# Where the transforms of the third weight set stand, and when the feed-forward loads are requested

## What was changed

The first sixteen folds rotate over eight PSUM banks instead of three. The second and third block of x are loaded in eight pieces instead of four, and set 1 runs three pieces behind set 0 in the first block. The eight folds of set 2 move from the third and fourth block's ends and gaps to the start and the second piece of the third block, with the loads of set 3 behind them. The output product's tile (1, 0) goes before (0, 3). The feed-forward weight chunks 14 and 15 and the bias are requested when the last tile's first quarter of the output product is done, and the residual tiles after the second, instead of after the fourth. Tile 0 of the feed-forward part takes all 16 chunks at once, and `lora_turn(1)` stands before `ffn_norm(0)`.

```diff
+    t_bones = l_const[1].start(sp, BONES[:, :], bones_d.ap())   # was behind the first block of x
-    NPART = [8, 4, 4, 4]
+    NPART = [8, 8, 8, 4]
+    FIRST_FOLDS = [4, 5, 6, 7, 0, 1, 2, 3, 4, 5, 6, 7, 4, 5, 6, 7]
     FOLD = [4, 5, 6]
+    def fold_bank():
+        n = nfold[0]
+        return FIRST_FOLDS[n] if n < 16 else FOLD[n % 3]
...
     for b in range(4):
         i0, i1 = 2 * b, 2 * b + 1
         n = NPART[b]
-        strips = []
-        if b == 3:
-            strips = [(lambda g=g: fold_w(("w", 2, 1), g)) for g in range(4)]
+        lag = 3 if b == 0 else 1
         if b >= 1:
             evacuate(i0 - 1)
             square(i0 - 1)
-        part(i0, 0)
-        if b == 0:
+        if b == 2:
             for g in range(4):
-                fold_w(first[3], g, act if g % 2 == 0 else dve)
-        if b >= 1:
-            norm(i0 - 2)
-            invert(i0 - 2)
-            normalize(i0 - 2)
-        for k in range(1, n):
+                fold_w(("w", 2, 0), g, both(g))
+            raw_load(("w", 3, 0))
+            center(("w", 2, 1))
+        for k in range(n):
             part(i0, k)
-            if strips:
-                strips.pop(0)()
-            part(i1, k - 1)
-            if strips:
-                strips.pop(0)()
-            if b >= 1 and k == 1:
+            if b == 0 and k == 1:
+                for g in range(4):
+                    fold_w(first[3], g, both(g))
+            if b >= 1 and k == 0:
+                norm(i0 - 2)
+                invert(i0 - 2)
+                normalize(i0 - 2)
+            if k >= lag:
+                part(i1, k - lag)
+            if b >= 1 and k == n // 2 - 1:
                 norm(i1 - 2)
                 invert(i1 - 2)
                 normalize(i1 - 2)
-            if b == 2 and k >= 2:
-                center(("w", 2, k - 2))
+            if b == 2 and k == 2:
+                for g in range(4):
+                    fold_w(("w", 2, 1), g, both(g))
+                raw_load(("w", 3, 1))
+                raw_load(("o", 0, 0))
+                raw_load(("o", 1, 0))
         evacuate(i0)
         square(i0)
-        if b == 2:
-            for g in range(2):
-                fold_w(("w", 2, 0), g)
-        part(i1, n - 1)
-        if b == 2:
-            for g in range(2, 4):
-                fold_w(("w", 2, 0), g)
-            raw_load(("w", 3, 0))
-        if b == 3:
-            raw_load(("w", 3, 1))
-            raw_load(("o", 0, 0))
-            raw_load(("o", 1, 0))
+        if b == 1:
+            center(("w", 2, 0))
+        for k in range(n - lag, n):
+            part(i1, k)
+        if b == 3:
+            center(("w", 3, 0))
             norm(i0)
             invert(i0)
-            center(("w", 3, 0))
...
-    for t, nn in ((0, 1), (0, 2), (0, 3), (1, 0)):
+    for t, nn in ((0, 1), (0, 2), (1, 0), (0, 3)):
         out_mm(t, nn, early)
...
         if t == 15:
             t_bbt = l_bbt.start(pool, BBT, bbt_d.ap())
+            pool.wait(y_tok[(15, 0)])
+            w_load(14)
+            w_load(15)
+            sp.wait(y_tok[(15, 0)])
+            t_bias = l_bias.start(sp, BIAS, bias_d.ap())
+            sp.wait(y_tok[(15, 1)])
+            for k in range(3):
+                x1r_load(k)
         attn_norm(t)
         next_norm(t)
-    t_out = y_tok[(15, 3)]
-    pool.wait(t_out)
-    w_load(14)
-    w_load(15)
-    sp.wait(t_out)
-    t_bias = l_bias.start(sp, BIAS, bias_d.ap())
-    for t in range(3):
-        x1r_load(t)
...
-    ffn_mm(0, 0, early)
-    ffn_mm(0, 1, early)
+    ffn_mm(0, 0, every)
+    ffn_mm(0, 1, every)
     lora_head(0)
-    ffn_mm(0, 2, early)
-    ffn_mm(0, 3, early)
-    for nn in range(4):
-        ffn_mm(0, nn, late)
+    ffn_mm(0, 2, every)
+    ffn_mm(0, 3, every)
     lora_head(1)
     lora_turn(0)
-    ffn_mm(1, 0, every)
+    ffn_mm(1, 0, every[:8])
     for nn in range(4):
         lora_mm(0, nn)
     ffn_half(0, 0)
     ffn_half(0, 1)
+    ffn_mm(1, 0, every[8:])
+    lora_turn(1)
     ffn_norm(0)
     x1r_load(3)
-    lora_turn(1)
```

More of the change, by code:

```diff
@@ L283, in fold_w @@
         i = raw_slot[job]
-        b = FOLD[nfold[0] % 3]
+        b = fold_bank()
         pe.wait(t_phit, centered[job], bank_free[b])
@@ L484, in build_nc @@
     sp.wait(xt_landed[0][-1])
-    t_bones = l_const[1].start(sp, BONES[:, :], bones_d.ap())
     t_sgn = l_const[2].start(sp, SGN, sgn_d.ap())
@@ L495, in part, with both @@
         project(i, [(r, c) for c in range(k * n, (k + 1) * n) for r in range(2)], fills)
+    def both(f):
+        return act if f % 2 == 0 else dve
     for b in range(4):
@@ L696, in transpose_xn, with x1r_load @@
         xnt_ready[t] = (l_xnt.name, l_xnt.sem, l_xnt.count)
+    l_bias = Landing(nc, "bias")
+    l_x1r = [Landing(nc, "x1r%d" % i) for i in range(3)]
+    l_out = [Landing(nc, "out%d" % i) for i in range(3)]
+    x1r_landed = {}
+    x1r_free = [None] * 3
+    out_stored = [None] * 3
+    def x1r_load(t):
+        sp.wait(x1_stored[t], x1r_free[t % 3])
+        x1r_landed[t] = l_x1r[t % 3].start(sp, X1R[t % 3], x1s_d.ap()[t * 128:(t + 1) * 128, :])
     early = list(range(14))
@@ L739, in build_nc @@
             x_load(t + 1)
-    t_out = y_tok[(15, 3)]
-    l_bias = Landing(nc, "bias")
-    l_x1r = [Landing(nc, "x1r%d" % i) for i in range(3)]
-    l_out = [Landing(nc, "out%d" % i) for i in range(3)]
-    pool.wait(t_out)
-    w_load(14)
-    w_load(15)
-    sp.wait(t_out)
-    t_bias = l_bias.start(sp, BIAS, bias_d.ap())
[L751 to L757, removed]
-    for t in range(3):
-        x1r_load(t)
     xat_ready = {}
```

## The computation

```python
# x: (8, 2048, 2048); W_q, W_kv, W_o, ffn W: (2048, 2048); 16 heads of 128
def attn(x):
    q, kv = (x @ W_q.T) per head, (x @ W_kv.T) per head
    qf, kvf = l2_normalize(fft(q)), l2_normalize(fft(kv))   # per head, over 128
    qv = qf * cumsum(kvf, over the sequence)
    return ifft(qv).real @ W_o.T
def ffn(x):
    base = x @ W.T + b                       # 2048 x 2048
    gates = softmax(top2(x @ gate_w.T + gate_b))
    return base + sum over the 2 experts of gates * (x @ A_e.T) @ B_e.T   # rank 16
x = x + layernorm(attn(layernorm(x)))
x = x + layernorm(ffn(layernorm(x)))
```

## Where the time went without the edit

| | |
|---|---|
| time, median of 3 runs | 1017.5 us (1017.07 to 1018.07) |
| the profiled execution's own time | 1017.06 us |
| its span on the slowest core (core 6) | 1015.1 us |
| spans of the eight cores | 1008.6 to 1015.1 us |
| TensorE (PE) busy | 979.7 us, 97% |
| VectorE (DVE) busy | 588.5 us, 58% |
| ScalarE (ACT) busy | 342.4 us, 34% |
| chain that ended last, by engine | PE 89%, DMA 6%, DVE 2%, issue 1%, ACT 1% |

### Profiler output for the unedited kernel

One profiled execution on the slowest core, in us unless ns is written; L12 is line 12 of the kernel. 1 busy time (PEld: TensorE's weight loads), 2 busy tenths in 40 slices (PEclk: granted clock), 3 DMA queues, 4 the chain that ended last, 5 costly groups with the idle time before them and its releaser, 6 DMA issues.

```text
span 1015.1 us, 14019 instructions; the slowest of 8 cores (1008.6 to 1015.1 us)
## 1 busy us (share of the span) xinstructions
PE 979.7 (97%) x5072; PEld 468.3 (46%) x5072; DVE 588.5 (58%) x846; ACT 342.4 (34%) x573; POOL 54.8 (5%) x106
## 2 busy tenths in 40 slices
PE   3989999999999999999999999999998999999996
PEld 2444444444444444444444444444444444444442
DVE  3134765455554456555467777666675656557565
ACT  5256666766667755656330000000000000000001
POOL 5000000000000000000001000000100000000000
PEclk9999999999999999999999999999998999999999
DMA  9995545565565222220085878877985233132222
GB/s 133 168 164 91 87 86 110 104 108 87 87 115 104 63 42 42 42 37 7 21 296 116 174 153 154 155 149 147 175 155 176 77 111 123 65 125 97 91 104 83
DMA packets 65667, 112.22 MB, mean 111 GB/s; under 512 B 37184, under 2 KB 45376, under 8 KB 63040
## 3 DMA queue, kind: packets, MB, share of 16 engines
q0 software_dynamic: 14688, 51.42, 32.9%
q1 hardware_dynamic: 50912, 59.91, 19.3%
HBM read 120.79 MB, written 33.55 MB: 152 GB/s over the span
## 4 chain that ended last, share of the span: by engine, by line
PE 89%; DMA 6%; DVE 2%; issue 1%; ACT 1%; DVEq 1%; SPq 0%; POOL 0%; ACTq 0%; POOLq 0%
PE PS L357 40%; PE PS L634 21%; PE PS L819 20%; DMA XT<-xt 4%; PE PS L291 3%; PE PS L771 1%; PE PS L315 1%; PE PS L826 1%; PE PS L396 1%; DMA XT<-wos 1%; DMA XT<-bias 1%; DMA WK<-wkv 1%; ACT WK L258 0%; DVEq L81 0%; SPq L695 0%
## 5 line engine op out<-in xcount | busy, mean ns | idle before, releaser
L357 PE MATMUL PS<-XT,WK 128*128 128x512 bf16 x2048 | 482.6, 380 | 3.2 <-DMA XT<-xt 3.2
L357 PEld LDWEIGHTS PS<-XT,WK 128*128 128x128 bf16 x2048 | 196.1, 98 | 220.0 <-issue 5.8
L634 PE MATMUL PS<-XT,VH 128*128 128x512 bf16 x1024 | 221.5, 379 | 1.3 <-DMA XT<-wos 1.3
L819 PE MATMUL PS<-WK,VH 128*128 128x512 bf16 x896 | 205.1, 381 | 0.0
L634 PEld LDWEIGHTS PS<-XT,VH 128*128 128x128 bf16 x1024 | 100.1, 98 | 122.3 <-issue 1.7
L819 PEld LDWEIGHTS PS<-WK,VH 128*128 128x128 bf16 x896 | 86.9, 98 | 101.3 <-issue 2.1
L389 DVE TENSOR_TENSOR WK<-WK 128x1024 bf16<-128x1024 bf16 x60 | 41.5, 692 | 151.6 <-ACT WK L381 147.6
L646 ACT ACTIVATE SM<-SM 128x1 f32<-128x1 f32 x48 | 14.2, 295 | 270.0 <-DVE SM L682 108.0
L273 ACT ACTIVATE WK<-PS 128x512 bf16<-128x512 f32 x120 | 70.4, 592 | 61.8 <-PE PS L291 60.4
L835 DVE TENSOR_TENSOR XT<-PS,XT 128x1024 f32<-128x1024 f32 x31 | 38.0, 1224 | 57.7 <-PE PS L802 51.2
L381 ACT ACTIVATE WK<-PS 128x1024 bf16<-128x1024 f32 x60 | 61.4, 1024 | 29.1 <-PE PS L357 25.7
(11 more groups left out here) (77 smaller groups left out, 600.0 us busy)
## 6 DMA issues: line engine op xcount, KB each, us to landing
out<-XT SPq DMA_DIRECT2D x15, 1024.0 KB, 4.8
WK<-wkv POOLq DMA_DIRECT2D x16, 512.0 KB, 6.4
WK<-wq POOLq DMA_DIRECT2D x16, 512.0 KB, 6.2
WK<-wot POOLq DMA_DIRECT2D x16, 512.0 KB, 8.4
wos<-VH SPq DMA_DIRECT2D x32, 256.0 KB, 8.6
XT<-wos SPq DMA_DIRECT2D x4, 2048.0 KB, 9.9
WK<-x POOLq DMA_DIRECT2D x16, 512.0 KB, 7.9
x1s<-WK SPq DMA_DIRECT2D x16, 512.0 KB, 4.6
```

What stands on the lines that cost most here:

```text
L357: return e.matmul(bank(bk + r), WF[s % 3][:, c * 256 + r * 128:c * 256 + (r + 1) * 128], XT[:, b * 8192 + c * 512:b * 8192 + (c + 1) * 512 ...
L634: return e.matmul(bank(bk), VH[:, c * 2048 + t * 128:c * 2048 + (t + 1) * 128], XT[:, nn * 8192 + c * 512:nn * 8192 + (c + 1) * 512], star ...
L819: pe.do(lambda e, c=c: e.matmul(bank(bk), VH[:, c * 2048 + t * 128:c * 2048 + (t + 1) * 128], wchunk(c, nn * 512, (nn + 1) * 512), start=( ...
```

## On the chip

The kernel needs nearly the same time, 0.24% less.

The kernel became faster by 0.24%: the ratio of after to before is 0.9976, with a 95% interval of 0.9966 to 0.9986. That is about 2.4 us of 1017.5, where 12.5 were forecast. The median of all its runs is 1015.7 us; a few executions in which a whole die ran at a lower clock are left out of the ratio. The profiled execution took 1015.59 us.

A forecast was written before the change was run, and what follows sets the result against it. The prediction took TensorE, busy 97% of the span, as the bound; 4.5 + 1.3 + 4.2 + 3.0 = 13.0 us gave 1004.5 us, taken as 1005.0 for small new waits, range 1001.5 to 1010.

The forecast's parts named there:

- No matmul is removed, so the gain is idle time and lowered clock: Whole kernel: TensorE is busy 97% of the span, so only its idle time and lowered-clock time can be given back.
- Small new waits: Whole kernel: an allowance for small new waits, taking the forecast from 1004.5 to 1005.0 us.
- the way to the other side: First feed-forward group and x loads: stalls of some 5 us at both, lowered clock behind, time near 1021 us; slower 0.03.
- The wait of 4.2 us for ScalarE's copy: Start of the feed-forward part: TensorE's wait behind the late bias, VectorE and ScalarE's copy should go whole, 4.2 us.
- 3 us of clock: Behind that feed-forward wait: clock at 0.91 over 40 us, worth at most 3.6 us, of which 3 us come back.
- Both the early bias and the order of the copy: Start of the feed-forward part: bias requested some 10 us earlier and copy no longer behind the norm remove the 4.2 us wait.
- The front: Start, folds and x loads: waits for centring, fold banks and x make 6.4 us, of which 4.5 us were counted.
- The output weights' wait of 1.3 us: Middle of the kernel: the wait for the last quarter of the output weights is covered by the tile put before it, 1.3 us.
- the DMA rate as a cap: x loads: x still arrives at the DMA engines' rate, one reason for counting 4.5 us instead of 6.4.

## Afterwards

### Why the prediction was wrong

The time is 1015.7 us, only 2.4 us under before by the ratio, because four of eight cores now wait for feed-forward weight chunks 14 and 15. The change lets tile 0 take all 16 chunks at once, some 3 us after the stage begins, at about 749 us on the slowest core (core 1); there chunk 15 landed at 754.85 us, 16.15 us after its request. TensorE stood still for 5.7 us and then ran 14 matmuls in 5.12 us instead of 3.19. With tile 0 in two steps again and nothing else undone, the kernel took 1008.6 us (0.9907 of before). With the whole change kept and only the 512 KB load of BBT (the experts' second weights) requested behind the chunks instead of ahead of them, it took 0.9905 of before, and no core waited. So the early demand and the load ahead in the queue lost 7 us of the gain together, and taking away either gives them back.

- *No matmul is removed, so the gain is idle time and lowered clock.* Right: TensorE's busy time on the slowest core is 979.4 us against 979.7.
- *Small new waits cost 0.5 us; a stall of some 5 us for chunks 14 and 15, with a lowered clock behind it, is only the way to the other side.* This is the step that failed: the price of the new waits. The stall that the prediction named and left out of its sum came, 5.7 us on core 1. The prediction worked out no time at which the chunks land against the time at which they are wanted. On core 1 the request came at 738.2 us, 9 us sooner than the 747.2 of the same core before, but the first use moved from 759.5 to 748.9 us, 10.6 us sooner, and the loads became slower: the middle of the two is 14.8 us from request to landing against 8.7 before. They stood behind a tile of x and BBT in their queue, requested 1.0 and 0.5 us ahead, where before they were requested 10 us behind both. Transposes and stores ran in the other queue; the share of the DMA engines from 740 to 760 us, 1.08, was no higher than the 1.09 of this core before. The Trainium skill, page "DMA: Bandwidth & Descriptors", section "Queues, rings and completion order", says that each DMA engine takes turns between the queues that have work, packet by packet; that would let the other queue's work slow the chunks too, but no run here took that work away.
- *The wait of 4.2 us for ScalarE's copy goes, and 3 us of clock with it.* Right where it could be seen: on core 6, the slowest before, the feed-forward part took 267.5 us and now takes 260.1, 7.4 us less against 7.2 forecast. It was read from the slowest core, though, and counted in full for the metric. The other cores had less to give: cores 3 and 4 of before waited 3.1 us at a full clock in that stage and took 263.5 and 263.7 us.
- *Both the early bias and the order of the copy do it.* Right in size, incomplete in mechanism: with the requests put back late and the order kept, the wait came back one tile later on seven of eight cores, up to 3.9 us, by way of tile 2's gates, and the kernel took 0.9941 of before instead of 0.9907. What the early bias would do without the new order was not run.
- *The front gives 4.5 us.* Somewhat over-sized: the front alone (the part up to the last projection) took 0.9968 of before, 3.3 us, with 4.5 at the edge of its interval. The waits for banks (4.1 us on core 6, ScalarE's and VectorE's together) and for x (3.2) went, but 4 to 5 us of waits for centring came. In the prologue the second and third raw tile are not centred when the banks are free (1.39 and 2.04 us on core 1), and at the third block of x the folds wait 2.93 us, since the tile of set 2 landed only at 52.5 us. The clock lost there too: from 25 to 60 us it was 1.00 on seven cores before, and is 0.95 on five cores of the kernel after. With these folds moved later again, the wait came back as up to 3.7 us for x. Both orders wait for data there; the prediction had named the DMA rate as a cap without following it to the folds' own tile.
- *The output weights' wait of 1.3 us is covered.* Right: no core of the kernel after waits for them.

With tile 0 in two steps the change has most of what its forecast wanted: 9.5 us by the ratio (7.4 to 11.5), where 12.5 were forecast. Of what still lacks, 1.2 us are the front's; that the rest comes from reading the gain off the slowest core, where each core has its own waits, is argued and not shown.

### What to carry to other kernels

When a consumer is moved to meet an earlier request, take the landing from the whole queue at that moment, and on every core: moving one 512 KB load from ahead of the request to behind it was worth 7 us here, and it was the smallest mend: the load needed last goes behind the one needed first. Work that does not need the late data yet (14 of 16 chunks for four banks) is worth keeping ahead of it: it gave 10 us of slack, 13 us from the start of the stage to the first use instead of 3. And a gain read from the slowest core is a gain only down to the next slowest; look at how the waits spread over all cores before adding them up.

### What the runs showed of the hardware

A few microseconds of standing still lower TensorE's clock on some cores and not on others. On the kernel after, waits of 5.7 and 4.5 us for the chunks went with a granted clock of 0.83 from 740 to 760 us, 2.6 us with 0.91, and 2.1 us with 1.00; before, 3.1 us went with 1.00 on cores 3 and 4 and with 0.91 on cores 1 and 7. The fall is seen in the matmuls just behind the wait, 5.12 us for 14 where 3.19 is usual, and is over within a few microseconds. The Trainium skill, page "TensorE: Matmul & The Clock Gate", section "What's actually happening", says that the clock is halved or full by how busy the engine has been of late; a fall right behind a wait agrees with it; the same 3.1 us with and without a fall is more than that sentence tells.

The same program does not spread its loads in time alike on the eight cores. In the profiled execution of the kernel after, the cores that waited for chunks 14 and 15 were 1, 3, 5 and 7. There chunk 15 took 14.5 to 16.9 us from request to landing, against 12.1 us or less for any load into XT on cores 0, 2, 4 and 6. The requests were spaced differently too: the tile of x stood 1.0 to 2.3 us ahead of the chunks on the four cores that waited, and 4.4 to 5.5 us on the others. That is not all of it: with BBT behind the chunks it stood 2.9 us or more ahead on every core, and the slowest load into XT still took 11.5 to 12.2 us on the odd cores and 10.1 to 10.5 on the even ones. The reason for that was not tried, and it need not be the same cores every time: in two other executions of the kernel after core 4 was among the slow ones (1010.4 and 1010.8 us, where it took 1003.9 in the profiled one).
